# A graph network of four residual layers: where the edges of each relation are counted, and four seams between stages

### What does this kernel compute?

```python
x = layernorm(x + sage(x))       # mean over incoming edges, two matrices, relu, + x
x = layernorm(x + rgcn(x))       # 16 relations, block-diagonal weights, two rounds
x = layernorm(x + conv(x))       # one matrix, mean over outgoing edges
x = layernorm(x + gcn_gat(x))    # a normalised round, then an attention round

# in rgcn, for each relation r:
mask = (edge_type == r)
s   = segment_sum(x[src] * mask[:, None], dst, N)
cnt = segment_sum(mask, dst, N)
out += blockdiag(s / maximum(cnt, 1.0)[:, None], W[r])
```

### Which lines change?

The counting per relation leaves `prepare_both`, which now counts once (`C = 1`) and keeps two more masks. In n0 a new stage, `count_relation`, does the same ten operations for one relation in every four batches; two small matmuls carry sums across partitions. `rel_ps` shrinks from two PSUM banks to one, and `count_ps` takes the other. Of the four repairs, one moves the square root and reciprocal for `dinv` to the third node pass; one halves the last full batch's normalisation between ScalarE and VectorE; one delays the wait for the head row and clears one slot of `acc`; one lets e1, e2 and e4 store rows of 256 columns to `seg_s` (before: 260 to `seg_d`), with the clearing of `seg_d`'s last rows moved into e5.

```diff
 # prepare_both
-                    w.C = C = RELS + 1 if with_rel else 1
+                    w.C = C = 1
-                    for r in range(C - 1):
-                        link(dve, dve.tensor_scalar(V[:, r, :], rec[:, :, 2], float(r), None, ALU.is_equal))
                     if with_rel:
-                        link(dve, dve.tensor_tensor(V[:, :, :], V[:, :, :], fw, ALU.mult))
-                        link(dve, dve.tensor_reduce(f2[:, :], V[:, 0:RELS, :].rearrange("p c t -> p t c"), AX.X, ALU.add))
-                        link(dve, dve.tensor_scalar(f2[:, :], f2[:, :], -1.0, 1.0, ALU.add, ALU.max))
-                        link(dve, dve.reciprocal(w_rel[:, :], f2[:, :]))
+                        link(dve, dve.tensor_copy(ed.samen[:, :], samen[:, :]))
+                        link(dve, dve.tensor_copy(ed.intail[:, :], intail[:, :]))
 # edge_pass
-                    link(dve, dve.memset(acc[:, :, :], 0.0))
+                    link(dve, dve.memset(acc[:, SLOTS - 1, :], 0.0))
-                    dve.wait_ge(put_head.sem, put_head.at(16))
                     dve.wait_ge(pe_step.sem, pe_step.at(1))
+                    if matrix is None:
+                        dve.wait_ge(put_head.sem, put_head.at(16))
                     if matrix is not None:
                         link(dve, dve.tensor_copy(carried[:, :], ps[:, 2, 0:aw]))
                         marks["carried"] = chain.base
                         dve.wait_ge(pe_step.sem, pe_step.at(3))
+                        dve.wait_ge(put_head.sem, put_head.at(16))
 # node_pass, TensorE
-                            other = one_kept[(s - 2) % BSLOTS]
-                            pe.wait_ge(other.sem, other.at(i + (s >= 2)))
+                            other = one_kept[(s - 1) % BSLOTS]
+                            pe.wait_ge(other.sem, other.at(i + (s >= 1)))
+                        def carry_counts(i, s, n, pp, r):
+                            if s != 2 or (isinstance(i, int) and i >= RELS):
+                                return
+                            pe.wait_ge(count_step.sem, count_step.at(i * COUNT_STEPS + 4))
+                            pe.matmul(count_ps[:, 0:1], ed.carry[:, :], ends2[:, 0:1], start=True, stop=True, skip_group_check=True)
+                            pe.matmul(count_ps[:, 1:2], ed.back[:, :], ends2[:, 1:2], start=True, stop=True, skip_group_check=True).then_inc(count_carried.sem, 1)
-                            batches(pe, (1, multiply), (2, turn), (0, spin))
+                            batches(pe, (1, multiply), (2, turn), (0, spin), (0, carry_counts))
 # node_pass, ScalarE; shared_rows is 3 for the last full batch of a pass with a norm
-                        for q in range(r):
+                        for q in range(r - shared_rows(n)):
...
+                    if kind == "conv":
+                        act.activation(cnt_nodes[:, :], cnt_nodes[:, :], ACT.Sqrt, bias=ones[:, 0:1]).then_inc(act_step.sem, 1)
...
 # node_pass, VectorE
+                    def count_relation(i, s, n, pp, r):
+                        if isinstance(i, int) and i >= RELS:
+                            return
+                        def step(ins, x):
+                            ins.then_inc(count_step.sem, 1)
+                            dve.wait_ge(count_step.sem, count_step.at(i * COUNT_STEPS + x))
+                        if s == 0:
+                            step(dve.tensor_scalar(hit[:, :], ed.rel[:, :], rel_ids[:, bass.ds(i, 1)], None, ALU.is_equal), 1)
+                            step(dve.tensor_tensor_scan(ahead[:, :], ed.same[:, :], hit[:, :], 0.0, ALU.mult, ALU.add), 2)
+                        if s == 1:
+                            step(dve.tensor_tensor_scan(behind[:, ::-1], ed.samen[:, ::-1], hit[:, ::-1], 0.0, ALU.mult, ALU.add), 3)
+                            dve.tensor_copy(ends2[:, 0:1], ahead[:, T - 1:T])
+                            step(dve.tensor_copy(ends2[:, 1:2], behind[:, 0:1]), 4)
+                        if s == 2:
+                            step(dve.tensor_tensor(ahead[:, :], ahead[:, :], behind[:, :], ALU.add), 5)
+                        if s == 3:
+                            dve.wait_ge(count_carried.sem, count_carried.at(i + 1))
+                            step(dve.tensor_copy(ends2[:, 2:4], count_ps[:, 0:2]), 6)
+                            step(dve.scalar_tensor_tensor(ahead[:, :], ed.inhead[:, :], ends2[:, 2:3], ahead[:, :], ALU.mult, ALU.add), 7)
+                            step(dve.scalar_tensor_tensor(ahead[:, :], ed.intail[:, :], ends2[:, 3:4], ahead[:, :], ALU.mult, ALU.add), 8)
+                            step(dve.tensor_tensor(ahead[:, :], ahead[:, :], hit[:, :], ALU.mult), 9)
+                            step(dve.tensor_tensor(rel_count[:, :], rel_count[:, :], ahead[:, :], ALU.add), 10)
-                        work = [(1, mark)] + work
+                        work = [(1, mark)] + work + [(0, count_relation)]
...
-                        dve.wait_ge(act_step.sem, act_step.base)
-                        link(dve, dve.reciprocal(dinv[:, :], cnt_nodes[:, :]))
+                        link(dve, dve.tensor_scalar(rel_count[:, :], rel_count[:, :], -1.0, 1.0, ALU.add, ALU.max))
+                        link(dve, dve.reciprocal(w_rel[:, :], rel_count[:, :]))
 # the passes
-        edge_pass("e1", ed, x1, D, seg_d, DW, w_rel, rel=rel_w[0], without=no_sum)
+        edge_pass("e1", ed, x1, D, seg_s, D, w_rel, rel=rel_w[0])
...
-        edge_pass("e4", ed, x3, DW, seg_d, DW, None)
+        edge_pass("e4", ed, x3, DW, seg_s, D, None)
```

More of the change, by code:

```diff
@@ L136, in gnn_kernel @@
         ed.rel = sb("rel", [P, T])
+        ed.samen = sb("samen", [P, T])
+        ed.intail = sb("intail", [P, T])
         w_rel = sb("w_rel", [P, T])
+        rel_ids = sb("rel_ids", [P, RELS])
         aux = sb("aux", [P, T, AUX])
@@ L158, in gnn_kernel @@
         batch_out = [counter(f"batch_out{k}") for k in range(BSLOTS)]
+        tail_out = counter("tail_out")
         sum_ready = [counter(f"sum_ready{k}") for k in range(PAIRS)]
@@ L161, in gnn_kernel @@
         rstd_ready = counter("rstd_ready")
+        count_step = counter("count_step")
+        count_carried = counter("count_carried")
         chain = counter("chain")
@@ L317, in _ @@
                 pool.iota(rel_iota[:, :], [[0, 3], [1, 32]], base=0, channel_multiplier=0, allow_small_or_imprecise_dtypes=True)
+                pool.iota(rel_ids[:, :], [[1, RELS]], base=0, channel_multiplier=0, allow_small_or_imprecise_dtypes=True)
                 pool.iota(part[:, :], [[0, 1]], base=0, channel_multiplier=1, allow_small_or_imprecise_dtypes=True).then_inc(pool_step.sem, 1)
@@ L1097, in node_pass @@
                     rel_one = sb("rel_one", [P, BSLOTS, T - PART * NBATCH, 96], BF16, tmp)
-                    rel_ps = tmp.enter_context(nc.psum_tensor("rel_ps", [P, 2, 1024], BF16))
+                    rel_ps = tmp.enter_context(nc.psum_tensor("rel_ps", [P, 1024], BF16))
+                    count_ps = tmp.enter_context(nc.psum_tensor("count_ps", [P, 512], F32))
+                    assert NBATCH % 2 == 1 and T - PART * (NBATCH - 1) <= 8 and NBATCH // BSLOTS >= RELS
+                    hit, ahead, behind, rel_count = (sb("count_" + n, [P, T], F32, tmp) for n in ("hit", "ahead", "behind", "sum"))
+                    ends2 = sb("count_ends", [P, 4], F32, tmp)
+                    COUNT_STEPS = 10
                     one_ready, one_turned, one_kept = idx_ready, relw_ready, prod_ready
@@ L1112, in view, with shared_rows @@
                     return a[NBATCH * BATCH:N, :]
+                def shared_rows(n):
+                    return R // 2 if norm and isinstance(n, int) and n == NBATCH - 1 else 0
                 def pairs(r):
@@ L1171, in spin @@
                         def spin(i, s, n, pp, r):
-                            other = one_kept[(s - 2) % BSLOTS]
-                            pe.wait_ge(other.sem, other.at(i + (s >= 2)))
+                            other = one_kept[(s - 1) % BSLOTS]
+                            pe.wait_ge(other.sem, other.at(i + (s >= 1)))
                             pe.wait_ge(one_ready[s].sem, one_ready[s].at(i + 1))
                             for q in range(relation_tiles(n)):
-                                last = pe.transpose(rel_ps[0:96, s % 2, q * P:(q + 1) * P], rel_one[:, s, q, :], identb[:, :])
+                                last = pe.transpose(rel_ps[0:96, (s % 2 * PART + q) * P:(s % 2 * PART + q + 1) * P], rel_one[:, s, q, :], identb[:, :])
                             last.then_inc(one_turned[s].sem, 1)
+                        def carry_counts(i, s, n, pp, r):
[4 more added lines that the diff above has]
+                            pe.matmul(count_ps[:, 1:2], ed.back[:, :], ends2[:, 1:2], start=True, stop=True, skip_group_check=True).then_inc(count_carried.sem, 1)
                         if kind == "sage":
-                            batches(pe, (1, multiply), (2, turn), (0, spin))
```

(41 more changed lines are left out.)

### What did one profiled run look like?

The page is one execution under the profiler, slowest core; times in us unless marked ns, Lnnn a source line. Parts: engine busy times, 40 slices in busy tenths (PEclk is TensorE's granted clock), DMA queues, the critical chain, the costliest instruction groups (busy, mean ns, idle before and its releaser), DMA issues. The chain is left out here.

```text
span 6632.4 us, 99980 instructions
## 1 busy us (share of the span) xinstructions
PE 4408.2 (66%) x20833; PEld 3170.1 (48%) x20833; DVE 4426.2 (67%) x12127; ACT 2636.0 (40%) x6493; POOL 4699.6 (71%) x4787
## 2 busy tenths in 40 slices
PE   7776544498898989989989989000008880005988
PEld 3322111377786767767767767000007770004666
DVE  8666554877888865558867766455436666666776
ACT  1332222355664223332245555344433332333555
POOL 3776777476777877778877757677677767776664
PEclk9575555799998999999999999555559995557999
DMA  1001000367995559975599966798668984557998
GB/s 20 2 2 12 2 2 14 102 203 259 304 307 170 144 182 302 306 256 145 143 346 397 393 222 200 274 307 309 204 202 299 307 289 145 153 154 275 362 350 293
DMA packets 559148, 1385.95 MB, mean 209 GB/s; under 512 B 162837, under 2 KB 321234, under 8 KB 559042
## 3 DMA queue, kind: packets, MB, share of 16 engines
q0 software_dynamic: 206240, 498.61, 26.3%
q1 hardware_dynamic: 296066, 578.31, 25.8%
q10 hardware_dynamic: 56736, 308.03, 11.5%
HBM read 913.84 MB, written 470.69 MB: 209 GB/s over the span
## 5 line engine op out<-in xcount | busy, mean ns | idle before, releaser
L1136 POOL DMA_INDIRECT in_n<-seg_d,ends_d x1955 | 1898.9, 971 | 687.0 <-issue 571.2
L1192 ACT COPY xT_n<-ps_n 128x512 f32<-128x512 f32 x975 | 509.1, 594 | 1373.9 <-PE ps_n L1153 1373.9
L1166 PE MATMUL ps_n<-w_g,xT_n 128*128 128x256 f32 x3128 | 761.9, 394 | 56.5 <-DVE u_n L1276 55.8
L1205 ACT ACTIVATE u_n<-u_n,scale_n 128x256 f32<-128x256 f32 x1564 | 796.6, 595 | 1.4 <-ACT u_n L1205 1.4
L1166 PE MATMUL ps_n<-w_root,xT_n 128*128 128x256 f32 x3128 | 765.4, 395 | 45.6 <-DVE u_n L1295 45.1
L1166 PEld LDWEIGHTS ps_n<-w_g,xT_n 128*128 128x128 f32 x3128 | 584.0, 193 | 185.6 <-issue 102.9
L1166 PEld LDWEIGHTS ps_n<-w_root,xT_n 128*128 128x128 f32 x3128 | 587.0, 194 | 174.1 <-issue 88.3
L1295 DVE TENSOR_TENSOR u_n<-ps_n,in_n 128x512 f32<-128x512 f32 x588 | 402.9, 685 | 383.0 <-DMA in_n<-seg_d,ends_d 231.6
L1153 PE MATMUL ps_n<-ident,in_n 128*128 128x128 f32 x3910 | 487.1, 275 | 83.9 <-DVE in_n L1256 43.5
L634 POOL DMA_INDIRECT sorted_lo<-outrec_lo,to_lo x400 | 385.5, 964 | 221.1 <-ACT to_lo L567 188.5
L1015 PE MATMUL ps_e<-acc_e,carry_d 128*128 128x260 f32 x8 | 3.3, 502 | 782.0 <-DVE acc_e L935 781.3
(11 more groups left out here) (366 smaller groups left out, 9868.1 us busy)
## 6 DMA issues: line engine op xcount, KB each, us to landing
in_n<-x SPq DMA_DIRECT2D x195, 768.0 KB
in_n<-x SPq DMA_DIRECT2D x130, 780.0 KB
x<-u_n ACTq DMA_DIRECT2D x130, 768.0 KB
y<-u_n ACTq DMA_DIRECT2D x130, 768.0 KB
in_n<-y SPq DMA_DIRECT2D x130, 768.0 KB
seg_d<-acc_e SPq DMA_DIRECT2D x600, 130.0 KB
seg_d<-res_e SPq DMA_DIRECT2D x400, 130.0 KB, 3.1
x<-u_n ACTq DMA_DIRECT2D x65, 780.0 KB
```

Of the source, the lines that this page charges most:

```text
L1136: pool.indirect_dma_start(out=inp[s][0][0:pp, q, :], out_offset=None, in_=ins[0][0][:, :], in_offset=bass.IndirectOffsetOnAxis(ap=o.ends[0 ...
L1166: last = pe.matmul(out_ps[0:pp, g, q * D:(q + 1) * D], xT[:, s % 2, g, z:z + pp], matrix[:, c, :], start=(bias is None and c == 0), stop=( ...
L1192: last = act.copy(xT[:, s % 2, g, 0:m * D], turn_ps[:, g, 0:m * D])
L1205: last = act.activation(u[s][0:pp, q, 0:D], u[s][0:pp, q, 0:D], ACT.Identity, bias=scale[0:pp, s, q, 1:2], scale=scale[0:pp, s, q, 0:1])
```

### How fast was the old version?

| | |
|---|---|
| median of three runs | 6649.1 us (6642.34 to 6653.65) |
| the profiled execution, own time | 6634.22 us |
| its span | 6632.4 us |
| VectorE busy | 4426.2 us (67%) |
| GpSimd busy | 4699.6 us (71%) |
| TensorE busy (matmul) | 4408.2 us (66%) |
| ScalarE busy | 2636.0 us (40%) |
| preparation, VectorE's first to last operation | 1160.2 to 1237.2 us |
| VectorE's last normalisation step of n0; e1's first operation | 2036.8; 2047.0 us |

### What did the forecast say?

The prediction took VectorE to bound the preparation, and the first node pass, paced by gathers before, once it counts there. Terms: -45 + 28 - 3.5 - 10 - 6 - 2 = -38.5, so 6610 us, range 6588 to 6638.

### What happened to the run time?

The kernel now needs 5.3% more time.

The kernel became slower: 6998.79 us median (6994.02 to 7002.43, four runs) against 6648.15 before, a ratio of 1.0532 with a 95% interval of 1.0518 to 1.0547. That is 351 us more, where 38 us less was forecast.

A forecast was written before the change was run, and what follows sets the result against it.

The forecast's parts named there:

- The preparation: Before the first edge pass, where VectorE alone sets the time: one count instead of seventeen saves 45 us, all on the path.
- VectorE was to become the limit of the first node pass: First node pass: 68 us of counting against 44 us of VectorE's slack, so 24, say 28 us longer.
- The way to a time that is not faster: First node pass: counting fills no gaps, pass grows 68 us or more, about 6652 us; chances 0.12 same, 0.05 slower.
- The 68 us: First node pass: VectorE's ten counting operations at an estimated 4.2 us a relation, for sixteen relations.
- The repairs: Seams and later passes: savings of 3.5 us, 10 us, 6 us and 2 us in the forecast's sum.
- The wait for the head row: 11.4 us in two passes, now to run beside the carry chain, saving about 10 us.
- The end of the first node pass: Seam behind that pass: the square root and the reciprocal leave it, saving about 3.5 us.
- the narrower rows: Rows stored narrower: few bytes move, 2 us allowed as saving.
- the other shared normalisations: Sharing the last normalisation was to save about 1.5 us in each of four passes.

### Why the forecast missed

The main cause of the measured outcome: to make room for the sums of the counting, the buffer of transposed relation columns shrank from two PSUM banks to one, and with it came a wait of one batch instead of two. ScalarE frees that buffer by the last operation of its turn, which stands behind a copy that itself waits for TensorE's transposes. So each batch of the first node pass became a chain through both engines: TensorE's wait for this copy grew from 7.9 to 328.0 us over the pass, and the pass from 526 to 940 us. With nothing but this wait put into the kernel before, it took 7019.75 us (a single run) instead of 6651.71; with the copy moved to the front of ScalarE's turn and everything else of the change kept, 6613.54.

Point by point:

- The preparation was to lose 45 us, all of it on the path: right. The stretch went from 77.0 to 30.9 us, 46.1 less.
- VectorE was to become the limit of the first node pass, which was to grow by 28 us: this is the step that failed. The pass grew by 414 us, and VectorE was busy for only 54% of its middle. The forecast took the pass to be set by gathers before and by VectorE's sum of work after, and priced only work that was added. It did not follow the wait that had become shorter in the diff through the queues of the engines. The sum itself was sound where the ring is open, in the run with the copy moved to the front: the counting's operations are 62 us busy, about 3.9 a relation (4.2 and 68 in all were forecast), VectorE is 93% busy at 8.1 us a batch, and the pass takes 24 us longer than before.
- The way to a time that is not faster was the hand-over to TensorE and the shorter PSUM buffer tying the engines together, with 68 us or more in the pass and about 6652 us in all: of the two, the shorter buffer was the right mechanism, and the price was wrong. The hand-over cost little: it stayed when the copy moved to the front, and the pass took 549.8 us. The 68 us were VectorE's work with nothing hidden. A ring is not priced by the work that is added but by the sum of its own steps. The trace of the kernel before had all of them: the 24 products of a batch take about 5.4 us, the row transposes 1.47, ScalarE's copy, square root, six normalisations, store and last copy about 5.1 from the end of the row transposes on, the relation transposes 0.3: some 12.3 us a batch against 7.7. That is 65 x 4.6 = 300 us before any effect on the clock, and it could have been worked out blind.
- The clock added to it. Mean granted clock in the middle of the pass fell from 0.97 to 0.80, and the same 1560 products took 475 us instead of 364. With the wait alone in the kernel before they took some 6.8 us a batch instead of 5.4; 12.3 and the 1.4 more make the 13.7 us a batch that this run took.
- The repairs were forecast at 21.5 us together. Without the counting and with both banks and the wait of two batches back, the kernel took 6583.55 us, 68 less than before (60 to 82 by the interval), of which the preparation is 46: the 22 that are left (14 to 36) agree with the forecast in sum. The traces confirm two parts, 12 of the 22 us. The wait for the head row, now beside the carry chain: from the last row's addition to the end of the head row it was 10.6 and 10.3 us in the two passes before and 6.9 and 6.6 after, 7.4 together where 10 was forecast. The end of the first node pass: from VectorE's last normalisation step to the first operation of the next pass it is 5.6 instead of 10.2 us. In the third node pass, where the square root and the reciprocal went, they are hidden: from its first gather to VectorE's first use of the reciprocal it is 13.3 us with them and without. The rest was not measured one by one. Single profiles cannot settle it: from the first node pass to the end, the two without the repairs took 4584.9 and 4598.8 us and the four with them 4581.0 to 4593.2. So what the narrower rows and the other shared normalisations are worth stays open.

The forecast time, about 6610 us for the shorter preparation, the repairs and a counting that VectorE limits, is what the kernel takes once ScalarE copies the relation columns first: 6613.54 us.

### What carries over to other kernels?

When a change takes a buffer from two slots to one, list who frees it and what stands ahead of that instruction in its engine's queue. If any of that waits for the engine that wants the buffer, the two engines take turns, and the new period is the sum of the ring's steps, however small the buffer's own work (here a copy of 0.5 us, and 13.7 us a batch instead of 7.7). The cure may cost nothing, as it did here: the operation that frees a scarce buffer goes to the front of its engine's turn.

A profile in which no engine and no queue is near full, and each waits for another once per iteration, was the mark of the ring here. Then the wait to look for is the one that is new, not the largest: here the largest, 242 us in 400 us, was ScalarE's wait for transposes, which was merely the other half of the ring.

### What was unexpected of the hardware?

The ring cost more than its steps in the kernel before add up to, since TensorE's clock was lower in it. In the changed kernel TensorE stood idle for 5.1 us ahead of each batch's relation transposes. In the batch shown above, the granted clock read 1.00 in this pause, 0.50 while TensorE did its first matmuls behind it (1812.9 to 1814.1 us) and 0.66 in the mean of the 24 products, which took 8.21 us. In the steady part of the pass the products took 6.96 to 8.21 us a batch. With the copy of the relation columns moved to the front of ScalarE's turn, the 24 products shown took 5.44 us, without a pause ahead of them and at 1.00. The granted clock is 1.0 at 2.4 GHz and 0.5 at 1.2 GHz; its mean of 0.80 in the middle of the pass says that two fifths of the stretch were at the lower level. The kernel before shows it now and then as well: behind a pause of 4.16 us for VectorE, 24 products took 8.43 us, at 0.64 in the mean.

```profile
1807.69 8.43 PE L1166 MATMUL ps_n<-w_wr,xT_n 128*128 128x256 f32 x24 [4.16 <-DVE u_n L1295]
```

This is also why the counting cost more inside the ring (52 us in the pass) than outside (26 to 30), as far as the rows tell: its matmuls lie in the ring and are 17.5 us busy, and the products took 475 us with the counting and 438 without, at a mean granted clock of 0.80 and 0.88 in the middle of the pass. That the lower clock is the reason for the longer products is read from these rows; no run held the clock fixed. The length of the pause alone does not set the clock: the run without the counting has the same pauses of about 5.1 us.
